# A new order of scores, copies and exponentials in an attention loop that keeps TensorE full

## The chip, the cores and the metric

The kernel runs on one core of a Trainium2 chip. The metric is device time in microseconds (us) of one execution, as the median of several.

## What is computed

Two transformer-like layers on an input x of 8 x 512 tokens with 256 channels, all in 32 bits:

```python
xn = layernorm(x)
x = x + attention(xn) + expert_choice_ffn(xn)       # first layer
xn = layernorm(x)
x = x + gelu_memory_read(xn) + top4_block_ffn(xn)   # second layer
```

The change lies in the first layer's attention, with 16 heads of width 64:

```python
q, k = rmsnorm(x @ Wq), rmsnorm(x @ Wk);  v = x @ Wv
gate = softplus(k . u_n / 8)
bias = -dist(i, j) * slope(head) * gate(j)          # -inf above the diagonal
y = softmax(q k^T / 8 + bias) v;  out = y @ Wproj
```

and in the expert FFN that is woven into the same loop: for each of 32 experts, 256 channels of its merged tokens go through `gelu(m @ w1 + b1) @ w2 + b2`.

## The kernel before

The program has a stage that routes tokens (to about 88 us of the trace), the attention loop (to about 1173 us) and the second layer. The function `attend` holds the attention loop. It makes 64 turns; turn s handles one pair of heads (h = 0 and 1) of one batch element, eight turns to an element. Each engine has its own list of instructions in program order, and semaphores tie the lists together: nothing is planned at run time.

The work of one pair is spread over several turns. In turn s TensorE does, in this order:

- `scores_3(s)`: scores of query chunk 3 (128 queries against 512 keys) for both heads; a product of qT and kT and, on top, one of qaug and kaug that adds the bias.
- `turn_p0(s-1)`: ten 128x128 transposes of the softmaxed scores `prob` of the pair before, head 0, into the banks bR.
- `project(s+2, 0)`: q, k, v of token chunk 0 for the pair after next (six matmuls of 386 columns into a bank of bQ).
- `turn_p1(s-1)`: the ten transposes of head 1; they wait till ScalarE and VectorE have copied head 0's out of bR.
- `turn_hidden` in turns with s%4 >= 2 (two transposes of an expert's hidden layer, after ScalarE's Gelu).
- `project(s+2, 1)`, then `scores_210(s)`: chunks 1, 2 and 0, with 256, 384 and 128 keys.
- `values(s-1)`: 16 matmuls of probT and v; it waits for all copies of probT.
- `hidden` in turns with s%4 < 2, `expert_output` in the others; 16 short matmuls each.
- `project(s+2, 2)`, `turn_q`, `turn_k`, `turn_aug` for pair s+1, `project(s+2, 3)`.
- in every eighth turn, `output` for the batch element that is complete (64 matmuls).

VectorE's `lows` write the masked scores, negated, from PSUM into `prob`, with the minimum of each row; each `low` counts up the semaphore `maxed`. ScalarE takes the exponential in place in `exps`, which also sums the row. VectorE multiplies by the reciprocal in `divide`, in two halves. `copy_p` moves transposed blocks from PSUM to probT: two of three blocks per head on ScalarE (signals pt0_A and pt1_A), one on VectorE (pt0_D and pt1_D). `square`, `mean_square`, `rsqrt`, `newton_step`, `gate_input`, `norm` and `gate` make the RMS norm and the gate for pair s+1. `gelu` in turns with s%4 == 2 works on the hidden layers of two experts and loads a table of ScalarE before and after. `take_raw` empties the projections out of bQ.

Eight PSUM banks are shared: bQ two, bR three (the last one is bY, too), bS three. `order` gives each tile of scores (chunk, head) its number in low, den and rec, and `place` its bank in bS and column. The kernel before adds bQ[0] to bS as a fourth bank, so that `scores(1)` waits for `take_raw` (raw_D), and in turns 62 and 63 for the jobs of `prepare`, which turn the second layer's weights in bQ (signal prep_done). bX, the bank of the experts' products, is bS[2].

Of the kernel before, what the change touches and what calls it, by code (L numbers as in the profile page):

```python
# [574 lines left out]
def attend(nc, t, out, g):  # L575
# [18 lines left out]
    with ExitStack() as ctx:  # L594
# [43 lines left out]
        bX = bS[2]  # L638
        bS = bS + [bQ[0]]
        order = [(c, h) for c in (3, 1, 2, 0) for h in range(2)]  # L640
        place = {(3, 0): (0, 0), (3, 1): (1, 0), (1, 0): (2, 0), (1, 1): (3, 0),
                 (2, 0): (1, 0), (2, 1): (0, 0), (0, 0): (1, 3 * P), (0, 1): (0, 3 * P)}
# [67 lines left out]
        with nc.Block() as block:  # L710
# [72 lines left out]
            def _(eng):  # L783
# [31 lines left out]
                def scores_3(s):  # L815
                    eng.wait_ge(maxed.sem, maxed.at(s - 1))
                    scores(3)

                def scores_210(s):
# [4 lines left out]
                    eng.wait_ge(raw_D.sem, raw_D.at(s + 2 if s + 2 < NTURN else NTURN - 1))  # L824
                    for n in jobs_at.get((s, 1), ()):
                        eng.wait_ge(prep_done.sem, prep_done.at(n))
                    scores(1)
                    eng.wait_ge(maxed.sem, maxed.at(s, 2))
                    if ends_in(s) is not None:
                        eng.wait_ge(hidT_done.sem, hidT_done.at(ends_in(s)))  # L830
                    scores(2)
# [64 lines left out]
                def turn_hidden(m, s):  # L896
                    eng.wait_ge(maxed.sem, maxed.at(s, 1))
                    eng.wait_ge(hid_done.sem, hid_done.at(m // 2))
                    for f in range(NF):
                        p = eng.transpose(bS[0][:, f * P:(f + 1) * P], hid[:, m % 2, f * P:(f + 1) * P], ident[:, :])  # L900
                    p.then_inc(pe_hT.sem, 1)

                def expert_output(m, s):
                    eng.wait_ge(maxed.sem, maxed.at(s, 4))
# [46 lines left out]
                for s in range(NTURN + 1):  # L951
# [12 lines left out]
                    prepare(s, 0)  # L964
                    if s > 0:
                        turn_p1(s - 1)
                    if ends_in(s) is not None:
                        turn_hidden(ends_in(s), s)
# [3 lines left out]
                    if s < NTURN:  # L972
                        scores_210(s)
                    if s > 0:
                        values(s - 1)
                    if begins_in(s) is not None:
                        hidden(begins_in(s), s)
                    if ends_in(s) is not None:
                        expert_output(ends_in(s), s)
                    if s < NTURN:  # L980
                        eng.wait_ge(maxed.sem, maxed.at(s, 4))
# [3 lines left out]
                    if s + 1 < NTURN:  # L985
                        turn_q(s + 1)
                        turn_k(s + 1)
                        turn_aug(s + 1)
                    if s + 2 < NTURN:
# [8 lines left out]
            def _(eng):  # L998
# [82 lines left out]
                for s in range(NTURN + 1):  # L1081
                    if s + 1 < NTURN:
                        square(s + 1)
                    if s > 0:
                        copy_p(s - 1, 0, 0)
                        copy_p(s - 1, 0, 2)
                    if s % 4 == 2:
                        gelu(s // 4)
                    elif s < NTURN:
                        exps(s, 3)  # L1090
                    prepare(s, 0)
                    if s > 0:
                        copy_p(s - 1, 1, 0)
                        copy_p(s - 1, 1, 2)
                    if s + 1 < NTURN:
                        rsqrt(s + 1)
                    if s % 4 == 2:
                        exps(s, 3)
                    prepare(s, 1)
                    if s + 2 < NTURN:  # L1100
                        take_raw(s + 2, 1)
                    if s + 1 < NTURN:
                        gate(s + 1)
                    if s < NTURN:
# [17 lines left out]
            def _(eng):  # L1122
# [47 lines left out]
                def lows(s, c):  # L1170
# [3 lines left out]
                    for h in range(2):  # L1174
                        i, at = place[c, h]
                        k = order.index((c, h))
                        eng.wait_ge(pe_s.sem, pe_s.at(s, {3: k + 1, 1: k + 1, 2: 8, 0: 8}[c]))
# [5 lines left out]
                def divide(s, half):  # L1183
# [3 lines left out]
                    for h in range(2):  # L1187
                        for c in ((3, 1), (2, 0))[half]:
# [13 lines left out]

                def add_bias(m):
# [5 lines left out]
                def copy_hidden(m):  # L1209
                    eng.wait_ge(pe_hT.sem, pe_hT.at(m))  # L1210
                    eng.wait_ge(pe_eo.sem, pe_eo.at(m - 1))
                    eng.tensor_copy(hidT[:, :, :], bS[0][:, 0:FW].rearrange("p (f q) -> p f q", f=NF)).then_inc(hidT_done.sem, 1)
# [501 lines left out]
```

## Time and profile before

| | |
|---|---|
| time, median of 3 runs | 1488.64 us (1487.67 to 1489.51) |
| profiled execution | 1487.67 us, its span 1485.9 us |
| TensorE busy | 1414.3 us, 95% of the span, 9680 matmuls |
| VectorE busy | 990.7 us, 67% |
| ScalarE busy | 914.2 us, 62% |
| GpSimd busy | 165.5 us, 11% |
| chain that ended last | TensorE 88%, ScalarE 4%, VectorE 1%, waiting for nothing shown 1% |
| DMA | 122.90 MB, mean 83 GB/s |

The span is what the profiler saw from the first to the last instruction; the execution's time is a little more. Busy time is the time in which an engine had an instruction running. PE stands for TensorE, DVE for VectorE, ACT for ScalarE, POOL for GpSimd. In the order of time, a row gives the start, the time that the merged instructions took, the engine, the line of the kernel, the operation and its tiles, the count, and in brackets how long the engine was idle before it and what ended that. Instructions on one engine overlap a little, so the difference of two starts says more than the duration. PEclk is the granted clock of TensorE as a share of 2.4 GHz; 0.50 is its lower level of 1.2 GHz.

### The profile page before, as it was taken

The numbers are of one execution on the slowest core, as the hardware profiler recorded it, in microseconds if no ns is written. First come the engines' busy times: TensorE is split into PE (matmuls) and PEld (weight loads), VectorE is DVE, ScalarE is ACT, GpSimd is POOL, SyncE is SP. The second block draws the span as 40 slices with busy tenths as digits, with TensorE's granted clock in tenths as the row PEclk, the third lists the DMA queues.
The fourth block names the chain that finished last, engine by engine and source line by source line (L and its number), as shares of the span: only waits on it lengthen the run. The fifth ranks groups of instructions, "written<-read, shape, count | busy, mean of one in ns | idle before, by whom it ended". The sixth has DMA issues, their size and how long they took to land.

```text
span 1485.9 us, 28161 instructions
## 1 busy us (share of the span) xinstructions
PE 1414.3 (95%) x9680; PEld 1089.7 (73%) x9680; DVE 990.7 (67%) x3164; ACT 914.2 (62%) x2292; POOL 165.5 (11%) x559
## 2 busy tenths in 40 slices
PE   3779999999999999999999999999998899999998
PEld 2566778777877877777777778777775778878787
DVE  5837885888587678757876885878587544444442
ACT  4637785878588577848866784877577433333332
POOL 4501110111011101101110110111011000000000
PEclk9779999999999999999999999999999999999999
DMA  5542322232223222323231322222230311111100
GB/s 202 193 161 79 99 94 80 80 121 71 93 67 108 83 85 76 114 67 102 96 98 61 99 94 80 80 97 84 75 94 6 87 39 40 40 39 40 39 15 29
DMA packets 88303, 122.90 MB, mean 83 GB/s; under 512 B 8561, under 2 KB 74466, under 8 KB 88162
## 3 DMA queue, kind: packets, MB, share of 16 engines
q1 hardware_dynamic: 85554, 116.35, 24.4%
q10 hardware_dynamic: 2608, 4.76, 0.9%
q8 instruction: 78, 1.28, 0.4%
q14 instruction: 63, 0.52, 0.1%
HBM read 101.69 MB, written 19.40 MB: 81 GB/s over the span
## 4 chain that ended last, share of the span: by engine, by line
PE 88%; ACT 4%; DVE 1%; issue 1%; DMA 0%; SPq 0%; ACTq 0%; DVEq 0%
PE at L797 18%; PE at L806 11%; PE at L882 10%; PE at L1467 8%; PE at L857 8%; PE at L923 7%; PE at L1503 6%; PE at L811 3%; PE at L892 2%; PE at L909 2%; PE at L849 2%; PE at L837 2%; PE at L1486 2%; PE at L842 2%; ACT L1063 1%; ACT probT L1054 1%
## 5 line engine op out<-in xcount | busy, mean ns | idle before, releaser
L1045 ACT ACTIVATE prob<-prob,low 128x512 f32<-128x512 f32 (+3 forms) x512 | 280.6, 550 | 70.5 <-DVE low L1178 70.5
L1178 DVE CUSTOM_DVE_ANT_0 prob<-at,mask 128x512 f32<-128x512 f32 (+3 forms) x512 | 220.4, 486 | 78.7 <-PE at L811 78.7
L1054 ACT ACTIVATE probT<-at 128x512 f32<-128x512 f32 (+1 forms) x256 | 131.5, 540 | 123.1 <-PE at L857 123.0
L806 PE MATMUL at<-kT,qT 64*128 64x512 f32 (+3 forms) x1024 | 194.0, 460 | 8.8 <-DVE up_lo L1231 5.0
L797 PE MATMUL at<-w_hi,cT_lo 128*128 128x386 f32 x512 | 197.3, 385 | 5.1 <-DVE area_raw L1127 4.3
L797 PE MATMUL at<-w_hi,cT_hi 128*128 128x386 f32 x512 | 174.8, 342 | 0.0
L797 PE MATMUL at<-w_lo,cT_hi 128*128 128x386 f32 x512 | 174.7, 341 | 0.0
L857 PEld LDWEIGHTS at<-ident,prob 128*128 128x128 f32 x1280 | 142.4, 141 | 40.0 <-issue 36.8
L857 PE MATMUL at<-ident,prob 128*128 128x128 f32 x1280 | 164.4, 275 | 2.1 <-DVE prob L1191 1.9
L1191 DVE TENSOR_SCALAR prob<-prob,rec 128x512 f32<-128x512 f32 (+3 forms) x512 | 163.3, 383 | 4.5
L882 PE MATMUL at<-probT,v 128*64 128x512 f32 (+3 forms) x1024 | 152.8, 440 | 0.1
L811 PE MATMUL at<-kaug,qaug 64*128 64x512 f32 (+3 forms) x512 | 142.9, 554 | 0.0
L882 PEld LDWEIGHTS at<-probT,v 128*64 128x64 f32 x1024 | 68.2, 137 | 74.0 <-issue 59.8
L806 PEld LDWEIGHTS at<-kT,qT 64*128 64x128 f32 x1024 | 84.5, 188 | 51.4 <-issue 40.2
L797 PEld LDWEIGHTS at<-w_hi,cT_lo 128*128 128x128 f32 x512 | 97.8, 191 | 32.0 <-DVE low L1178 20.2
L1007 ACT ACTIVATE area_raw<-at 128x386 f32<-128x386 f32 x192 | 93.8, 489 | 35.2 <-PE at L797 33.5
L923 PE MATMUL at<-w_proj,area_y 128*128 128x256 f32 x512 | 112.2, 379 | 0.0
L923 PEld LDWEIGHTS at<-w_proj,area_y 128*128 128x128 f32 x512 | 97.0, 190 | 12.8
L797 PEld LDWEIGHTS at<-w_lo,cT_hi 128*128 128x128 f32 x512 | 98.4, 192 | 0.0
L797 PEld LDWEIGHTS at<-w_hi,cT_hi 128*128 128x128 f32 x512 | 97.6, 191 | 0.0
L1045 ACT ACTIVATION_READ_ACCUMULATOR prob<-prob,low 128x1 f32 x512 | 96.0, 187 | 0.0
L1653 DVE TENSOR_TENSOR hT_lo<-area_y,hT_hi 128x512 fp32r<-128x512 f32 x64 | 44.3, 692 | 67.5 <-ACT hT_hi L1560 67.3
(216 smaller groups left out, 2563.4 us busy)
## 6 DMA issues: line engine op xcount, KB each, us to landing
area_w<-in_L_ffn_w SPq DMA_DIRECT2D x64, 1024.0 KB, 5.6
bias<-in_L_ffn_w SPq DMA_DIRECT2D x160, 32.0 KB, 3.7
x_in<-in_L_attn_x SPq DMA_DIRECT2D x8, 512.0 KB, 5.8
xr<-in_L_attn_x SPq DMA_DIRECT2D x8, 512.0 KB, 4.0
eo_d<-eo SPq DMA_DIRECT2D x32, 128.0 KB, 1.8
x_d<-xr SPq DMA_DIRECT2D x8, 512.0 KB, 2.9
area_raw<-x_d SPq DMA_DIRECT2D x8, 512.0 KB, 4.0
out<-area_raw SPq DMA_DIRECT2D x8, 512.0 KB, 2.9
```

Of the source, the lines that this page charges most:

```text
L797: m = eng.matmul(bQ[n % 2][:, 0:W], a[:, (j // HP) % 2, k, n * P:(n + 1) * P], w[:, k, j % HP, :], start=start, stop=(k == KC - 1 and a is ...
L806: eng.matmul(bS[i][:, at:at + (c + 1) * P], qT[rows, c * P:(c + 1) * P], kT[rows, 0:(c + 1) * P], start=True, stop=False)
L811: m = eng.matmul(bS[i][:, at:at + (c + 1) * P], qaug[rows, c * P:(c + 1) * P], kaug[rows, 0:(c + 1) * P], start=False, stop=True)
L857: m = eng.transpose(bR[i][:, at:at + P], prob[s % 2][h][:, off[c] + kc * P:off[c] + (kc + 1) * P], ident[:, :])
L882: m = eng.matmul(bY[h * D:(h + 1) * D, kc * P:T], v[:, s % 3, kc, h * D:(h + 1) * D], probT[h][:, offT[kc]:offT[kc + 1]], start=(kc == 0), ...
L923: m = eng.matmul(bQ[n % 2][:, 0:C], yT[:, h, n * P:(n + 1) * P], w_proj[:, h, :], start=(h == 0), stop=(h == HP - 1))
L1007: eng.activation(raw[:, j % 2, n, :], bQ[n % 2][:, 0:W], ACT.Copy).then_inc(raw_A.sem, 1)
L1045: eng.activation(sl, sl, ACT.Exp, scale=-1.0, bias=low[:, i:i + 1], accum_out=den[:, i:i + 1]).then_inc(exp_done.sem, 1)
L1054: eng.activation(probT[h][:, x:y], bR[i][:, 0:y - x], ACT.Copy).then_inc(done.sem, 1)
L1178: eng.tensor_tensor_reduce(out=prob[s % 2][h][:, off[c]:off[c + 1]], in0=bS[i][:, at:at + (c + 1) * P], in1=mask[:, (NT - 1 - c) * P:T], s ...
L1191: p = eng.tensor_scalar(sl, sl, rec[:, k:k + 1], None, ALU.mult)
L1467: m = eng.matmul(bank[:, :], w[:, k, :], x[:, b % 2, k, :], start=start, stop=(k == KC - 1 and w is hi and x is xT_hi))
```

## The change

The change writes the lists of the three engines in another order, and gives the tiles of scores other banks. No instruction is dropped and none added.

- Banks: bS has three banks again, bX is bS[0], and the transposes of `turn_hidden` go to bX. The tiles are numbered by chunks 3, 2, 1, 0.
- TensorE: `scores(2)` moves between `project(s+2, 0)` and `turn_p1`; it waits for the first low of chunk 3. `scores(1)` and `scores(0)` stay after `project(s+2, 1)` and wait for three lows. `scores_3` takes over the waits for the bias add of `hidden` and for `eo_done`. `hidden` and `turn_hidden` move ahead of `values`; `expert_output` moves between `turn_aug` and `project(s+2, 3)`.
- ScalarE: `gelu` moves ahead of the copies of head 0; `exps(s, 3)` then comes in every turn after those copies; `exps(s, 2)` moves between `rsqrt` and the copies of head 1; `gate` comes ahead of `take_raw(s+2, 1)`; `copy_y` comes between `exps(s, 1)` and `exps(s, 0)`.
- VectorE: `lows(s, 2)` moves between `mean_square` and `copy_p(s-1, 1)`; `add_bias` and `copy_hidden` come after the last lows, ahead of `divide`, whose halves are chunks 3 and 2, then 1 and 0.

The diff, cut to its core:

```diff
-        bX = bS[2]
-        bS = bS + [bQ[0]]
-        order = [(c, h) for c in (3, 1, 2, 0) for h in range(2)]
-        place = {(3, 0): (0, 0), (3, 1): (1, 0), (1, 0): (2, 0), (1, 1): (3, 0),
-                 (2, 0): (1, 0), (2, 1): (0, 0), (0, 0): (1, 3 * P), (0, 1): (0, 3 * P)}
+        bX = bS[0]
+        order = [(c, h) for c in reversed(range(NT)) for h in range(2)]
+        place = {(3, 0): (0, 0), (3, 1): (1, 0), (2, 0): (2, 0), (2, 1): (0, 0),
+                 (1, 0): (1, 0), (1, 1): (2, 0), (0, 0): (1, 2 * P), (0, 1): (2, 2 * P)}
...
                 def scores_3(s):
                     eng.wait_ge(maxed.sem, maxed.at(s - 1))
-                    scores(3)
-
-                def scores_210(s):
                     if begins_in(s - 1) is not None:
                         eng.wait_ge(biased.sem, biased.at(begins_in(s - 1)))
                     if s > 1 and ends_in(s - 1) is not None:
                         eng.wait_ge(eo_done.sem, eo_done.at(ends_in(s - 1)))
-                    eng.wait_ge(raw_D.sem, raw_D.at(s + 2 if s + 2 < NTURN else NTURN - 1))
-                    for n in jobs_at.get((s, 1), ()):
-                        eng.wait_ge(prep_done.sem, prep_done.at(n))
+                    scores(3)
+
+                def scores_2(s):
+                    eng.wait_ge(maxed.sem, maxed.at(s, 1))
+                    scores(2)
+
+                def scores_10(s):
+                    eng.wait_ge(maxed.sem, maxed.at(s, 3))
                     scores(1)
-                    eng.wait_ge(maxed.sem, maxed.at(s, 2))
-                    if ends_in(s) is not None:
-                        eng.wait_ge(hidT_done.sem, hidT_done.at(ends_in(s)))
-                    scores(2)
                     scores(0)
...
                 def turn_hidden(m, s):
-                    eng.wait_ge(maxed.sem, maxed.at(s, 1))
+                    eng.wait_ge(maxed.sem, maxed.at(s, 4))
...
                     prepare(s, 0)
+                    if s < NTURN:
+                        scores_2(s)
                     if s > 0:
                         turn_p1(s - 1)
-                    if ends_in(s) is not None:
-                        turn_hidden(ends_in(s), s)
                     if s + 2 < NTURN:
                         project(s + 2, 1)
                     prepare(s, 1)
                     if s < NTURN:
-                        scores_210(s)
-                    if s > 0:
-                        values(s - 1)
+                        scores_10(s)
                     if begins_in(s) is not None:
                         hidden(begins_in(s), s)
                     if ends_in(s) is not None:
-                        expert_output(ends_in(s), s)
-                    if s < NTURN:
-                        eng.wait_ge(maxed.sem, maxed.at(s, 4))
+                        turn_hidden(ends_in(s), s)
+                    if s > 0:
+                        values(s - 1)
...
                         turn_aug(s + 1)
+                    if ends_in(s) is not None:
+                        expert_output(ends_in(s))
...
                         square(s + 1)
+                    if s % 4 == 2:
+                        gelu(s // 4)
                     if s > 0:
                         copy_p(s - 1, 0, 0)
                         copy_p(s - 1, 0, 2)
-                    if s % 4 == 2:
-                        gelu(s // 4)
-                    elif s < NTURN:
+                    prepare(s, 0)
+                    if s < NTURN:
                         exps(s, 3)
-                    prepare(s, 0)
+                    if s + 1 < NTURN:
+                        rsqrt(s + 1)
+                    if s < NTURN:
+                        exps(s, 2)
                     if s > 0:
                         copy_p(s - 1, 1, 0)
                         copy_p(s - 1, 1, 2)
+                    prepare(s, 1)
                     if s + 1 < NTURN:
-                        rsqrt(s + 1)
-                    if s % 4 == 2:
-                        exps(s, 3)
-                    prepare(s, 1)
+                        gate(s + 1)
                     if s + 2 < NTURN:
                         take_raw(s + 2, 1)
-                    if s + 1 < NTURN:
-                        gate(s + 1)
                     if s < NTURN:
                         exps(s, 1)
-                        exps(s, 2)
-                        exps(s, 0)
                     if s > 0:
                         copy_y(s - 1)
                     prepare(s, 2)
+                    if s < NTURN:
+                        exps(s, 0)
...
                     prepare(s, 0)
+                    if s < NTURN:
+                        lows(s, 2)
                     if s > 0:
                         copy_p(s - 1, 1)
-                    if ends_in(s) is not None:
-                        copy_hidden(ends_in(s))
...
                         lows(s, 1)
-                        lows(s, 2)
                         lows(s, 0)
+                    if begins_in(s) is not None:
+                        add_bias(begins_in(s))
+                    if ends_in(s) is not None:
+                        copy_hidden(ends_in(s))
                     if s < NTURN:
                         divide(s, 0)
-                    if begins_in(s) is not None:
-                        add_bias(begins_in(s))
```

## Rows read from the trace of the kernel before

**Rows 1.** One batch element: length; busy PE, PEld, DVE, ACT, POOL (count); PEclk, DMA

```profile
508.00:641.00 133.00, 131.84 (x970) 100.68 (x969) 99.42 (x330) 95.92 (x255) 14.50 (x60) 1.00 0.27 89
```

**Rows 2.** Order of time on TensorE, turn with s%4 = 1

```profile
581.79 1.13 PE L806 MATMUL at<-kT,qT 64*128 64x512 f32 x4
...
585.28 1.25 PE L857 MATMUL at<-ident,prob 128*128 128x128 f32 x10
...
587.53 0.70 PE L806 MATMUL at<-kT,qT 64*128 64x256 f32 x4
...
588.18 0.81 PE L806 MATMUL at<-kT,qT 64*128 64x384 f32 x4
...
589.00 0.39 PE L806 MATMUL at<-kT,qT 64*128 64x128 f32 x4
...
589.38 2.38 PE L882 MATMUL at<-probT,v 128*64 128x512 f32 x16
591.69 1.07 PE L892 MATMUL at<-area_w,tok 128*32 128x256 f32 x16
592.69 0.45 PE L797 MATMUL at<-w_hi,cT_lo 128*128 128x386 f32 x1
...
596.31 1.13 PE L806 MATMUL at<-kT,qT 64*128 64x512 f32 x4
```

**Rows 3.** The same in the two turns behind it

```profile
601.53 0.41 PE L900 MATMUL at<-ident,hid 128*128 128x128 f32 x2 [0.46 <-ACT hid L1063]
...
612.06 1.13 PE L806 MATMUL at<-kT,qT 64*128 64x512 f32 x4
...
626.82 1.13 PE L806 MATMUL at<-kT,qT 64*128 64x512 f32 x4
```

**Rows 4.** Order of time on ScalarE in the turn of rows 2

```profile
582.41 1.06 ACT L1013 ACTIVATE area_sq<-area_raw 128x1024 f32<-128x1024 f32 x1
...
584.81 0.71 ACT L1045 ACTIVATE prob<-prob,low 128x512 f32<-128x512 f32 x1
...
586.22 0.96 ACT L1054 ACTIVATE probT<-at 128x512 f32<-128x512 f32 x2
587.41 0.22 ACT L1017 ACTIVATE lnv<-ssq 128x16 f32<-128x16 f32 x1 [0.23 <-DVE ssq L1134]
...
587.88 0.49 ACT L1007 ACTIVATE area_raw<-at 128x386 f32<-128x386 f32 x1
```

**Rows 5.** Order of time on VectorE in the same turn

```profile
587.29 0.55 DVE L1201 COPY probT<-at 128x384 f32<-128x384 f32 x1
...
590.78 0.55 DVE L1178 CUSTOM_DVE_ANT_0 prob<-at,mask 128x384 f32<-128x384 f32 x1
```

**Rows 6.** ScalarE's groups by shape, 242 to 1040 us: busy, mean ns, idle before

```profile
L1045 ACT ACTIVATE prob<-prob,low 128x384 f32<-128x384 f32 x96 | 57.6, 600 | 0.0
L1054 ACT ACTIVATE probT<-at 128x512 f32<-128x512 f32 x96 | 56.8, 592 | 100.4 <-PE at L857 100.3
```

**Rows 7.** Order of time on ScalarE around Gelu, turn with s%4 = 2

```profile
599.46 1.28 ACT L1063 ACT_TABLE_LOAD   x1
600.75 0.63 ACT L1063 ACTIVATE hid<-hid 128x512 f32<-128x512 f32 x1
...
602.70 0.60 ACT L1054 ACTIVATE probT<-at 128x512 f32<-128x512 f32 x1
```

**Rows 8.** Order of time on TensorE, first turn, turns 62 and 63

```profile
116.81 1.94 PE L892 MATMUL at<-area_w,tok 128*32 128x256 f32 x16 [2.61 <-DVE low L1178]
...
1139.74 1.22 PE L806 MATMUL at<-kT,qT 64*128 64x256 f32 x4 [4.99 <-DVE up_lo L1231]
...
1157.26 0.71 PE L806 MATMUL at<-kT,qT 64*128 64x256 f32 x3 [2.10 <-DVE downT_lo L1231]
```

**Rows 9.** Busy time and clock, behind the first wait and in turn 64

```profile
116.80:120.00 3.20, 3.19 (x20) 1.93 (x21) 3.16 (x14) 2.70 (x12) 0.78 (x4) 0.50 0.12 9
1165.10:1170.70 5.60, 3.67 (x33) 3.57 (x33) 4.47 (x11) 3.33 (x8) 0.52 (x1) 1.00 0.08 26
```

More of the change, by code:

```diff
@@ L896, in turn_hidden, with expert_output @@
                 def turn_hidden(m, s):
-                    eng.wait_ge(maxed.sem, maxed.at(s, 1))
+                    eng.wait_ge(maxed.sem, maxed.at(s, 4))
                     eng.wait_ge(hid_done.sem, hid_done.at(m // 2))
                     for f in range(NF):
-                        p = eng.transpose(bS[0][:, f * P:(f + 1) * P], hid[:, m % 2, f * P:(f + 1) * P], ident[:, :])
+                        p = eng.transpose(bX[:, f * P:(f + 1) * P], hid[:, m % 2, f * P:(f + 1) * P], ident[:, :])
                     p.then_inc(pe_hT.sem, 1)
-                def expert_output(m, s):
-                    eng.wait_ge(maxed.sem, maxed.at(s, 4))
+                def expert_output(m):
                     eng.wait_ge(hidT_done.sem, hidT_done.at(m))
@@ L978, in _ @@
                     if ends_in(s) is not None:
-                        expert_output(ends_in(s), s)
-                    if s < NTURN:
-                        eng.wait_ge(maxed.sem, maxed.at(s, 4))
+                        turn_hidden(ends_in(s), s)
+                    if s > 0:
+                        values(s - 1)
                     if s + 2 < NTURN:
@@ L1176, in lows @@
                         k = order.index((c, h))
-                        eng.wait_ge(pe_s.sem, pe_s.at(s, {3: k + 1, 1: k + 1, 2: 8, 0: 8}[c]))
+                        eng.wait_ge(pe_s.sem, pe_s.at(s, 8 if c < 2 else k + 1))
                         eng.tensor_tensor_reduce(
@@ L1187, in divide @@
                     for h in range(2):
-                        for c in ((3, 1), (2, 0))[half]:
+                        for c in ((3, 2), (1, 0))[half]:
                             k = order.index((c, h))
@@ L1201, in copy_p, with copy_hidden @@
                     eng.tensor_copy(probT[h][:, x:y], bR[1][:, 0:y - x]).then_inc(done.sem, 1)
+                def copy_hidden(m):
+                    eng.wait_ge(pe_hT.sem, pe_hT.at(m))
+                    eng.wait_ge(pe_eo.sem, pe_eo.at(m - 1))
+                    eng.tensor_copy(hidT[:, :, :], bQ[1][:, 0:FW].rearrange("p (f q) -> p f q", f=NF)).then_inc(hidT_done.sem, 1)
                 def add_bias(m):
@@ L1211, in copy_hidden @@
                     eng.wait_ge(pe_eo.sem, pe_eo.at(m - 1))
-                    eng.tensor_copy(hidT[:, :, :], bS[0][:, 0:FW].rearrange("p (f q) -> p f q", f=NF)).then_inc(hidT_done.sem, 1)
+                    eng.tensor_copy(hidT[:, :, :], bX[:, 0:FW].rearrange("p (f q) -> p f q", f=NF)).then_inc(hidT_done.sem, 1)
                 def copy_expert_output(m):
```

## The prediction

> **What bounds the kernel now.** I read the table of the 40 slices and of the engines first, then the windows of one batch, then the order of time of each engine through four turns, and the waits last. In a batch of eight turns in the middle, TensorE is busy 131.84 of 133.00 us at full clock, VectorE 99.4 and ScalarE 95.9 [rows 1]. So each microsecond that TensorE newly waits is added to the end, and there is next to nothing to win: no edit takes an instruction away.
>
> I call a turn s with s%4 below 2 (it holds `hidden`) a begin turn, one with s%4 = 2 (ScalarE runs `gelu` in it) a gelu turn, and one with s%4 = 3 a last turn. Time within a turn counts from the start of `scores(3)` on TensorE. A begin turn takes 14.52 us (581.79 to 596.31) without one wait [rows 2]. The gelu turn takes 15.75 (596.31 to 612.06) and the last turn 14.76 (612.06 to 626.82) [rows 2, 3]. The last turn's extra 0.24 is `turn_hidden`; the gelu turn's other 0.99 is waiting, of which the 0.46 for Gelu's output is one [rows 3].
>
> **What the order becomes.** On TensorE the pieces of a turn are the same. Three things move that matter.
>
> 1. `scores(2)` comes between `project(s+2, 0)` and `turn_p1`, and `hidden` or `turn_hidden` comes ahead of `values`.
> 2. On ScalarE `exps(s, 2)` comes between `rsqrt` and `copy_p(s-1, 1, ...)`. The chain to `values` through probT1 gets longer by it.
> 3. On ScalarE `gelu` comes ahead of all `copy_p`, where it came after the first two.
>
> **Begin turns, cost 0.** `turn_p1` starts at 3.49 now [rows 2] and is due at 3.49 + 0.82 (`scores(2)`, 588.18 to 589.00) = 4.31. `values` is due at 7.59 + 1.00 for `hidden` = 8.59 [rows 2]. Is ScalarE ready? It ends `rsqrt` at 6.09 (587.88), since `rsqrt` waits until 5.62 for the mean square of VectorE, which nothing moves [rows 4]. VectorE then goes to `lows(s, 2)` at 5.50, where it now copies probT (587.29), and its first tile is done 0.55 later, at 6.05 [rows 5]; so `exps(s, 2)` starts at 6.09 and takes 2 x 0.60 [rows 6], and the two copies take 0.96 [rows 4]: 8.25. From a result of ScalarE to TensorE it takes 0.15 (Gelu ends at 601.38, its reader starts at 601.53) [rows 3, 7]. 8.40 is before 8.59: hidden, with a cover of 0.2. `scores(1)` and `scores(0)` wait for the low of tile 5 at 6.05; they are due at 6.56 (0.82 later than 587.53) [rows 2]: hidden, by 0.5. If both covers fail by a little, say 0.3 in each of the 32 begin turns, that is 10 us.
>
> **Last turns, +0.57.** `values` is due at 7.59 + 0.24 for `turn_hidden` = 7.83; the copies are there at 8.40 as above. TensorE waits 0.57, and 14.76 becomes 15.33. Nothing later in the turn takes this back, as TensorE is the full engine.
>
> **Gelu turns, +1.25.** ScalarE's square ends 1.68 into the turn [rows 4] and `gelu` with its two table loads takes 3.24 (599.46 to 602.70) [rows 7], so it ends at 4.92. The first copy takes 0.59 [rows 6], so the first wait of `turn_p1` ends at 5.51 + 0.15 = 5.66 where TensorE came at 4.31: it waits 1.35. Behind the copies (0.96, to 5.88) ScalarE has `exps(s, 3)` (1.41), `rsqrt` (0.47) and `exps(s, 2)` (1.20), then the copies for `values` (0.96) [rows 4, 6]: 9.92, at TensorE 10.07. TensorE is there at 7.83 + 1.35 = 9.18 and waits 0.89. The turn takes 14.52 + 0.24 + 1.35 + 0.89 = 17.00 against 15.75. In place of the old waits (0.99) stand 2.24.
>
> **The waits that look bad and cost nothing.** `scores(3)` now waits for `eo_done` of the turn before, as bX shares a bank with it. TensorE issues `expert_output` ahead of `project(s+2, 3)`, some 1.2 us before the turn ends, and VectorE's last `divide` is over about then; the bias add is done by about 0.4 us before the next `scores(3)` (an estimate from the same chain: in the last turn `divide` ends near 14.5, the add near 14.9, the turn at 15.33). Queued behind it on VectorE is only `lows(s, 3)`, which needs `scores(3)` anyway. If it failed, an add of 0.4 in 31 turns would be 12 us. `divide` in another split (3,2 then 1,0), the later `exps(s, 0)` and the loads of the DMA queue have more than a microsecond before anyone needs them.
>
> **The two ends, -10.1.** With `bQ[0]` no longer a fourth bank of scores, `scores(1)` need not wait for the weight preparation in turns 62 and 63. These waits are 4.99 and 2.10 now, and each is followed by matmuls at half clock; the first turn has one of 2.61 ahead of `hidden` (for the fourth low, which VectorE reaches only after `norm`; after the change it reaches it before), also followed by half clock [rows 8]. Upper bound: the three waits, 9.70, and about 1.6 for the clock behind each (3.2 us at 0.50 [rows 9]), 14.5. Lower bound: half of the waits, 4.9, because turn 62 is a gelu turn whose ScalarE chain becomes the bound and turn 63 then waits for `exps(s, 0)`. Following the three engines' queues I get 2.6 for the first turn, 3.5 and 4.0 for the last two: 10.1.
>
> **Sum.** Fifteen pairs of gelu and last turn lie outside these ends: 15 x (1.25 + 0.57) = 27.3. The profiled execution took 1487.67 us (span 1485.9; the 1.8 around it stay as they are): 1487.67 + 27.3 - 10.1 = 1504.9. The median of the runs is 0.97 above the profiled one, so 1505.8, or 1506.
>
> **TensorE's clock.** New waits of 1.35 and 0.89 stand in a gelu turn. The rows show half clock (0.50 for 3.2 us) after TensorE had been idle 2.61 us, and full clock (1.00) in a stretch of 5.6 us in which it worked only 3.67, most of it on transposes, and was idle for 1.9 [rows 8, 9]. I take no fall. The Trainium skill ("TensorE: Matmul & The Clock Gate", Part 4) says that transposes don't count as busy for the gate in the way other matmuls do. By that, the 1.35 of waiting and the ten transposes behind it would be one long pause, and the clock would fall in each gelu turn. The stretch of transposes at 1.00 speaks against it here.
>
> **The rivals.**
>
> *The clock falls in each gelu turn.* For it: half clock followed the pauses of 2.61, 4.99 and 2.10 us, and two pauses lie close together here. Against: the stretch at 1.00 above. Price 1.6 each, 15 x 1.6 = 24: 1530.
>
> *The begin turns lose too.* The cover at `values` is 0.2, thin against waits inferred to 0.1. Price 0.3 x 32 = 10: 1516. Nothing in the rows makes a copy later than 8.25, so it needs a slower release than 0.15.
>
> *Faster: probT1 is in time for `values` in gelu and last turns.* Then the last turns cost nothing and the gelu turns 1.25 - 0.89 = 0.36, 15 x 0.36 = 5.4, and the ends give 10.1: 1488.6 + 5.4 - 10.1 = 1484. It decides once a pair costs under 10.1 / 15 = 0.67. For it: ScalarE is idle from 4.43 to 5.62, and if `rsqrt` came earlier all would. Against: its start hangs on VectorE's mean square behind `take_raw` behind `project(s+2, 0)`, which stay where they are.
>
> *The change makes no difference:* gains at the ends at their upper bound 14.5 and a pair at 1.0 cancel: 1489.
>
> **How the numbers follow.** Forecast 0.63 (1498 to 1513: the ends between 4.9 and 14.5, each of the two turns 0.1 off either way), begin turns lose too 0.15, clock 0.11, faster 0.07, no difference 0.04. The range 1496 to 1524 holds the first two. Two kernels within 0.2% (3 us) can't be told apart: faster 0.07, same 0.04, slower 0.89.
>
> **What would show it.** Begin turns at 14.5 us; gelu turns near 17.0 with one wait of TensorE ahead of the first transposes of `turn_p1` (1.35, for ScalarE's probT) and one ahead of `values` (0.9); last turns near 15.3 with one of 0.6 ahead of `values`; a batch near 136.6 where it was 133.0; no wait for `up_lo` or `downT_lo`. I would be wrong if `scores(3)` waits for the expert's bias add, if the granted clock of a gelu turn is below 1, or if ScalarE's order hides `gelu` in another way.

## The result and the profile after

| | before | after |
|---|---|---|
| median of 4 runs | 1488.16 us (1485.82 to 1489.51) | 1524.45 us (1522.12 to 1527.57) |
| ratio | 1 | 1.0251, 95% interval 1.0226 to 1.0277 |
| profiled execution, its span | 1487.67, 1485.9 us | 1521.72, 1520.0 us |

The change costs 2.5%. The forecast was 1506, 1.2%, by itself 1498 to 1513; 1524.45 lies above that and just above the wide range 1496 to 1524. The sign is right, the size is half of what came. One of the twelve executions of the kernel of experiment 2 took 1787.78 us at a granted clock of 0.74 and is left out of its median.

The engines and one batch element (length, then busy time of PE, PEld, DVE, ACT, POOL with counts, PEclk, DMA share, GB/s), to be read beside [rows 1]:

```profile
PE 1440.8 (95%) x9680; PEld 1086.6 (71%) x9680; DVE 991.7 (65%) x3164; ACT 912.1 (60%) x2292; POOL 163.6 (11%) x559
508.28:646.79 138.51, 135.45 (x969) 100.37 (x968) 99.36 (x328) 95.81 (x254) 14.30 (x60) 1.00 0.26 86
```

The batch is 5.5 us longer than in [rows 1]. VectorE and ScalarE are busy as before, while TensorE is busy 3.6 us more with the same matmuls. So 3.6 of the 5.5 are not waiting. The clock is 1.00 throughout this batch.

The same order of time on TensorE as [rows 2] and [rows 3]: a begin turn from 599.31, the gelu turn from 614.18, the last turn from 631.24 (start, duration, idle before and what ended it):

```profile
599.31 1.13 PE L805 MATMUL at<-kT,qT 64*128 64x512 f32 x4
...
602.90 0.92 PE L805 MATMUL at<-kT,qT 64*128 64x384 f32 x4
...
603.92 1.31 PE L854 MATMUL at<-ident,prob 128*128 128x128 f32 x10
604.99 0.42 PE L796 MATMUL at<-w_hi,cT_lo 128*128 128x386 f32 x1
...
607.25 1.07 PE L889 MATMUL at<-area_w,tok 128*32 128x256 f32 x16
608.25 2.38 PE L879 MATMUL at<-probT,v 128*64 128x512 f32 x16
...
614.18 1.13 PE L805 MATMUL at<-kT,qT 64*128 64x512 f32 x4
...
619.87 1.28 PE L854 MATMUL at<-ident,prob 128*128 128x128 f32 x10 [1.01 <-ACT probT L1050]
...
624.12 2.37 PE L879 MATMUL at<-probT,v 128*64 128x512 f32 x16 [0.50 <-ACT probT L1050]
...
628.46 0.60 PE L846 MATMUL at<-ident,ag 128*68 128x128 f32 x4
628.99 1.07 PE L905 MATMUL at<-area_w,hidT 128*32 128x256 f32 x16
...
631.24 1.13 PE L805 MATMUL at<-kT,qT 64*128 64x512 f32 x4
...
639.21 0.44 PE L897 MATMUL at<-ident,hid 128*128 128x128 f32 x2
639.66 2.38 PE L879 MATMUL at<-probT,v 128*64 128x512 f32 x16
...
646.79 1.13 PE L805 MATMUL at<-kT,qT 64*128 64x512 f32 x4
```

Three things are to be seen. The begin turn has no wait and takes 14.87 us where it took 14.52. The two waits of the gelu turn are the ones forecast, each about 0.35 shorter than forecast. And the last turn, 15.55 us, has no wait large enough to be marked.

Turns of a kind have the same length within 0.2 us, but for the seven begin turns that hold `output` (28.4 before, 28.7 after, also 0.33 more). So the loop can be summed by turns (start to start of `scores(3)`; the costs are sums of the rows, not of the rounded lengths):

| | before | after | number | cost |
|---|---|---|---|---|
| begin turn | 14.53 | 14.86 | 31 | +10.0 |
| gelu turn | 15.75 | 17.07 | 15 | +19.8 |
| last turn | 14.78 | 15.55 | 15 | +11.5 |
| turn 0 / 62 / 63 | | | | -2.8 / -2.0 / -1.5 |

Turn 1 to the start of turn 62 is 41.3 longer, and with -6.3 at the ends the loop is 35.0 longer. The spans differ by 34.1: the loop starts 1.2 later, although the code ahead of it is the same, and what follows it is 2.1 shorter. That start moves from 89.6 us (before) and 90.7 (after) to 97.0 in one of the kernels below, so medians carry some noise that turns don't.

The two ends of the loop, beside [rows 8], the first for turn 1, the second for turn 63:

```profile
121.41 1.13 PE L805 MATMUL at<-kT,qT 64*128 64x512 f32 x4 [0.63 <-DVE qT L1164]
...
1187.67 2.08 PE L805 MATMUL at<-kT,qT 64*128 64x512 f32 x4 [3.40 <-DVE eo L1219]
```

The waits of 4.99, 2.10 and 2.61 are gone as forecast, but turn 62 has waits of 1.58 and 0.91 for probT and ends in a new one of 3.40 for the expert's bias add. The matmuls behind that one run at half clock (0.50 in the next 3.3 us): 2.08 where they take 1.13.

### The profile page after: what moved, and what is told of

It reads as the page before. It is cut to its first block, busy times and chain, and to the rows that moved or that the text cites. A ratio compares the mean times of both kernels' runs of the same rounds, so it can differ in the third digit from the quotient of the medians.

```text
span 1520.0 us, 28001 instructions
## 1 busy us (share of the span) xinstructions
PE 1440.8 (95%) x9680; PEld 1086.6 (71%) x9680; DVE 991.7 (65%) x3164; ACT 912.1 (60%) x2292; POOL 163.6 (11%) x559
## 4 chain that ended last, share of the span: by engine, by line
PE 81%; ACT 8%; issue 3%; DVE 1%; ACTq 0%; DVEq 0%
PE at L796 17%; PE at L879 10%; PE at L805 9%; PE at L854 8%; PE at L1469 8%; PE at L919 7%; PE at L1505 6%; ACT prob L1041 2%; PE at L889 2%; PE at L905 2%; ACT probT L1050 2%; PE at L1488 2%; PE at L810 2%; PE at L834 2%; PE at L839 2%
## 5 line engine op out<-in xcount | busy, mean ns | idle before, releaser
L1041 ACT ACTIVATE prob<-prob,low 128x512 f32<-128x512 f32 (+3 forms) x512 | 281.7, 553 | 28.7 <-DVE low L1174 26.9
L1174 DVE CUSTOM_DVE_ANT_0 prob<-at,mask 128x512 f32<-128x512 f32 (+3 forms) x512 | 224.9, 486 | 111.7 <-PE at L810 111.6
L805 PE MATMUL at<-kT,qT 64*128 64x512 f32 (+3 forms) x1024 | 198.5, 470 | 5.3 <-DVE eo L1219 3.4
L854 PEld LDWEIGHTS at<-ident,prob 128*128 128x128 f32 x1280 | 138.5, 142 | 79.3 <-issue 78.7
L854 PE MATMUL at<-ident,prob 128*128 128x128 f32 x1280 | 168.3, 279 | 17.8 <-ACT probT L1050 16.7
L879 PEld LDWEIGHTS at<-probT,v 128*64 128x64 f32 x1024 | 74.6, 136 | 91.5 <-issue 74.4
L805 PEld LDWEIGHTS at<-kT,qT 64*128 64x128 f32 x1024 | 78.0, 185 | 55.1 <-issue 50.9
```

The source lines that it names most:

```text
L805: eng.matmul(bS[i][:, at:at + (c + 1) * P], qT[rows, c * P:(c + 1) * P], kT[rows, 0:(c + 1) * P], start=True, stop=False)
L854: m = eng.transpose(bR[i][:, at:at + P], prob[s % 2][h][:, off[c] + kc * P:off[c] + (kc + 1) * P], ident[:, :])
L879: m = eng.matmul(bY[h * D:(h + 1) * D, kc * P:T], v[:, s % 3, kc, h * D:(h + 1) * D], probT[h][:, offT[kc]:offT[kc + 1]], start=(kc == 0), ...
L1041: eng.activation(sl, sl, ACT.Exp, scale=-1.0, bias=low[:, i:i + 1], accum_out=den[:, i:i + 1]).then_inc(exp_done.sem, 1)
L1174: eng.tensor_tensor_reduce(out=prob[s % 2][h][:, off[c]:off[c + 1]], in0=bS[i][:, at:at + (c + 1) * P], in1=mask[:, (NT - 1 - c) * P:T], s ...
```

## The experiments

"Before" and "after" are the two kernels above. Ratios are to the kernel before on the same chip.

**1. The split of the scores alone.** The kernel before, with `scores(0)` taken out of `scores_210` to where the kernel after has `scores(2)`, between `project(s+2, 0)` and `turn_p1`:

```diff
-                    scores(0)
...
+                    if s < NTURN:
+                        eng.wait_ge(maxed.sem, maxed.at(s, 2))
+                        scores(0)
```

> The kernel before, with one thing of the change: a piece of scores is taken out of the middle of the turn and put between project(s+2, 0) and turn_p1 (chunk 0 here, as the banks of the kernel before allow it without a new wait). No engine's work changes. Theory A (TensorE's pieces cost by their neighbours: a block of scores with 64 rows between two blocks with 128 rows costs an entrance and an exit, 0.34 us a turn in the changed kernel): begin turns go from 14.52 to between 14.7 and 14.9, the time from 1488 to between 1500 and 1510. Theory B (the pieces have fixed lengths, as the prediction had it, and the 0.34 in the changed kernel are waits for lows or copies that the profile does not show as such): begin turns stay at 14.5, the time within 2 us of before.

1498.42 us, ratio 1.0069 (1.0044 to 1.0094). Begin turns 14.88, last turns 15.11, gelu turns 15.75 as before. The order of time on TensorE of a begin turn with no wait in it:

```profile
574.52 1.13 PE L806 MATMUL at<-kT,qT 64*128 64x512 f32 x4
...
578.10 0.49 PE L806 MATMUL at<-kT,qT 64*128 64x128 f32 x4
578.34 0.31 PE L811 MATMUL at<-kaug,qaug 64*128 64x128 f32 x2
578.58 1.31 PE L856 MATMUL at<-ident,prob 128*128 128x128 f32 x10
...
589.38 1.13 PE L806 MATMUL at<-kT,qT 64*128 64x512 f32 x4
```

The split costs the begin turn 0.35 though the piece has only 128 keys. In [rows 2] the same `scores(0)` stands behind other scores and takes 0.38 to the next piece; here it takes 0.48. The rest lies in the pieces around it. No wait shows in the turn, and VectorE and ScalarE keep their order. In gelu turns the piece fills the wait for Gelu, so it costs nothing there; one of 0.28 for a low of the scores, ahead of `expert_output`, stands in that turn instead.

**2. The other moves of a gelu turn alone.** The kernel before with `turn_hidden` behind `project(s+2, 1)` and `copy_y` ahead of `exps(s, 0)`:

```diff
-                    if ends_in(s) is not None:
-                        turn_hidden(ends_in(s), s)
...
+                    if ends_in(s) is not None:
+                        turn_hidden(ends_in(s), s)
```

> The kernel before with the two orders of the change that shorten a wait of the gelu turn, and none of the others: turn_hidden comes after project(s+2, 1), so that it doesn't wait for Gelu, and copy_y comes ahead of exps(s, 0), so that turn_aug doesn't wait for it. If these two waits are all that is between 15.75 and 14.76 (0.71 ahead of turn_hidden and 0.28 ahead of turn_aug), gelu turns come to 14.8 and the time falls by 0.95 x 16 = 15, to 1473. Rival: scores(2) now waits for the copy of the hidden layer, which comes about when it is due, and what is won ahead of turn_hidden is lost there: only 0.28 x 16 = 4.5, to 1484.

1488.78 us, ratio 0.9997 (0.9978 to 1.0015). No difference, where 1473 or 1484 was expected: the gelu turn gets 0.13 shorter (15.62), the last turn 0.12 longer (14.90) without a wait. The wait for Gelu is gone, and the same turn has another, not the one that the rival named:

```profile
606.42 0.38 PE L900 MATMUL at<-ident,hid 128*128 128x128 f32 x2
...
611.61 1.07 PE L909 MATMUL at<-area_w,hidT 128*32 128x256 f32 x16 [0.52 <-DVE low L1179]
```

`expert_output` waits for a low of the scores, which VectorE reaches behind `norm`, and `norm` waits for ScalarE's late `rsqrt`. So in this kernel, and in that of experiment 1, which has a wait in the same place, ScalarE's queue, late by Gelu, bounds the turn although TensorE's pieces stand in another order.

**3. Gelu back.** The kernel after, with Gelu behind all four copies of probT, and in gelu turns the copies of head 1, then `rsqrt`, `exps(s, 3)` and `exps(s, 2)`:

```diff
-                    if s % 4 == 2:
-                        gelu(s // 4)
                     if s > 0:
                         copy_p(s - 1, 0, 0)
                         copy_p(s - 1, 0, 2)
+                    if s % 4 == 2:
+                        gelu(s // 4)
...
+                    if s > 0:
+                        copy_p(s - 1, 1, 0)
+                        copy_p(s - 1, 1, 2)
```

> The changed kernel, with ScalarE's gelu, exps(s, 3), rsqrt and copies of head 1 in the order of before (exps(s, 2) behind them). TensorE's order stays the changed one. Theory A (order of ScalarE costs the waits ahead of turn_p1 and values, 1.01 and 0.50 shown in gelu turns and about 0.2 in last turns, and the neighbours cost the rest): gelu turns from 17.06 to 15.4, last turns from 15.55 to 15.35, begin turns stay at 14.86; 29 us less, 1495. Theory B (ScalarE's order makes all of the loss, begin turns included): below 1485, with begin turns at 14.5.

1507.93 us, ratio 1.0138 (1.0114 to 1.0163), 13 us above what was expected. The gelu turn takes 16.29 where 15.4 was expected. With both waits for probT gone, two smaller ones take their place:

```profile
620.39 0.60 PE L846 MATMUL at<-ident,ag 128*68 128x128 f32 x4 [0.20 <-ACT area_y L1055]
...
623.67 1.09 PE L805 MATMUL at<-kT,qT 64*128 64x512 f32 x3 [0.41 <-DVE eo L1221]
```

The second is the wait of `scores(3)` for the expert's bias add, which the prediction had priced at nothing. It does not show in the gelu turn of the kernel after, where 1.51 of waiting stand ahead of it. The last turns fall by 0.1 only, to 15.45: the rest of their loss is not ScalarE's order.

**4. `exps(s, 2)` behind the copies of head 1, alone.** The kernel after with

```diff
-                    if s < NTURN:
-                        exps(s, 2)
                     if s > 0:
                         copy_p(s - 1, 1, 0)
                         copy_p(s - 1, 1, 2)
+                    if s < NTURN:
+                        exps(s, 2)
```

> The changed kernel with exps(s, 2) behind the copies of head 1, gelu still ahead of everything. By the prediction's chain, the wait ahead of values goes (0.50 in gelu turns, 0.2 in last turns) and the 1.0 ahead of turn_p1 stays: 0.7 x 15.5 = 11 us less, 1513; gelu turns 16.55, last turns 15.35, begin turns 14.86. Rival: the wait ahead of values is for VectorE's copy or for the products' own queue, then nothing changes (1524).

1511.3 us, ratio 1.0151 (1.0114 to 1.0188). The gelu turn takes 16.50, 0.57 less, and the last turn 15.45, 0.1 less:

```profile
612.76 1.13 PE L805 MATMUL at<-kT,qT 64*128 64x512 f32 x4
...
618.46 1.28 PE L854 MATMUL at<-ident,prob 128*128 128x128 f32 x10 [1.01 <-ACT probT L1050]
...
621.76 0.44 PE L897 MATMUL at<-ident,hid 128*128 128x128 f32 x2
622.13 2.38 PE L879 MATMUL at<-probT,v 128*64 128x512 f32 x16
...
629.25 1.13 PE L805 MATMUL at<-kT,qT 64*128 64x512 f32 x4
```

The first wait stays at 1.01 and the one ahead of `values` is gone: `turn_hidden` takes its own 0.37 up to `values`. So the two waits have two causes, as the prediction had it: Gelu ahead of the copies, and `exps(s, 2)` ahead of the second pair.

**5. The banks of the last turns alone.** The kernel before with `prepare(s, 1)` of turns 62 and 63 behind the scores, on all three engines:

```diff
-                    for n in jobs_at.get((s, 1), ()):
+                    for n in jobs_at.get((s, 0), ()):
...
-                    prepare(s, 1)
+                    if s == NTURN:
+                        prepare(s, 1)
...
+                    if s < NTURN:
+                        prepare(s, 1)
```

> The kernel before, with the weight preparation of slot 1 in turns 62 and 63 (prepare(s, 1)) moved from ahead of the scores to behind them on all three engines; everything else stays. The waits of 4.99 and 2.10 us on TensorE ahead of scores(1) should go, and the half clock behind them (1.6 each). If these waits are what the ends cost, the time falls by 7 to 10 us, to between 1477 and 1480. Rival: the two turns are bound by VectorE and ScalarE anyway, and the wait moves to the transposes or the copy of the hidden layer: less than 3 us, as the changed kernel gained only 3.6 us in these turns.

1486.06 us, ratio 0.9972 (0.9953 to 0.9990): a small gain, 4 us where 7 to 10 or less than 3 was expected. In place of the 4.99 and the 2.10 stand four waits in the two turns: 0.99 for a low, 1.52 for `up_lo`, 1.05 for `downT_lo`, and

```profile
1148.79 0.76 PE L942 MATMUL at<-ident,w1n 128*128 128x128 f32 x4 [3.12 <-DVE backT L1238]
```

**6. Experiment 3 with `expert_output` ahead of `turn_q`** instead of behind `turn_aug`, to have the bias add sooner:

```diff
+                    if ends_in(s) is not None:
+                        expert_output(ends_in(s))
...
-                    if ends_in(s) is not None:
-                        expert_output(ends_in(s))
```

> The changed kernel with ScalarE's old order as in the run a_act, and with expert_output between project(s+2, 2) and turn_q. In a_act scores(3) waited 0.41 for the expert's bias add behind each gelu turn, and turn_aug stood 0.18 longer before expert_output than before a projection. Theory: both go, in gelu turns 0.6 and in last turns 0.2, 12 us less than a_act (1507.9): 1496. Rival: VectorE's chain (ScalarE's gate, lows, two divides) is what is late in the gelu turn, so that the wait of scores(3) only turns into one for kT or qT: 1504 or more.

1522.01 us, ratio 1.0194 (1.0166 to 1.0222), worse than experiment 3 and than both forecasts. At the end of gelu turns (16.54) the wait for `eo` is still there and longer, 0.53 for 0.41. Last turns (16.00), which had none in experiment 3, now end in one, too. Gelu turns also have a new wait of 0.48, ahead of `expert_output`, for VectorE's copy of the hidden layer. First the start of `scores(3)`, then VectorE's copy of q just ahead of it, in the last turn of this kernel:

```profile
649.53 1.09 PE L805 MATMUL at<-kT,qT 64*128 64x512 f32 x3 [0.51 <-DVE eo L1221]
```

```profile
647.17 0.75 DVE L1166 TENSOR_SCALAR qT<-at,q_scale 128x512 f32<-128x512 f32 x1 [1.40 <-PE at L834]
...
648.97 0.41 DVE L1221 TENSOR_TENSOR eo<-at,bias 128x256 f32<-128x256 f32 x1
```

In experiment 3 the copy of q waits 0.27. Here the transposes of q come later by the length of `expert_output`, VectorE waits 1.40 for them, and the bias add is queued behind that copy and the second half of `divide`. The product was early, but its reader was not.

**7. Gelu first alone.** The kernel before with `gelu` ahead of `copy_p(s-1, 0, 0)`:

```diff
+                    if s % 4 == 2:
+                        gelu(s // 4)
                     if s > 0:
                         copy_p(s - 1, 0, 0)
                         copy_p(s - 1, 0, 2)
-                    if s % 4 == 2:
-                        gelu(s // 4)
-                    elif s < NTURN:
+                    if s % 4 != 2 and s < NTURN:
```

> The kernel before with one edit: in gelu turns ScalarE runs gelu ahead of the copies of head 0. Theory (prediction's chain): turn_p1 is due 3.49 into the turn and the first copy is there at 5.66, TensorE waits 2.2 where it waited 0.71 ahead of turn_hidden, and turn_aug's 0.28 may stay: gelu turns from 15.75 to between 16.9 and 17.2, the rest unchanged; 16 x 1.2 to 1.5 = 19 to 24 us more, 1507 to 1511. Rival: Gelu starts earlier and so turn_hidden and the chain of norm come earlier by as much; then less than 8 us.

1515.87 us, ratio 1.0165 (1.0136 to 1.0193), more than the 1507 to 1511 expected. Nine of the fifteen gelu turns take 16.8 to 17.0, six of them 18.4 to 18.6. All have the same wait of about 2.0. Ten transposes behind it, first in one of the long turns, then in one of the short ones:

```profile
479.24 2.02 PE L857 MATMUL at<-ident,prob 128*128 128x128 f32 x10 [2.02 <-ACT probT L1054]
...
753.40 1.28 PE L857 MATMUL at<-ident,prob 128*128 128x128 f32 x10 [2.02 <-ACT probT L1054]
```

The window behind the first has the granted clock 0.57, that behind the second 1.00:

```profile
479.24:482.00 2.76, 2.76 (x14) 2.76 (x15) 0.83 (x2) 1.45 (x5) 0.00 (x0) 0.57 0.03 6
```

**8. Gelu between the copies of head 0 and head 1.** The kernel after with

```diff
-                    if s % 4 == 2:
-                        gelu(s // 4)
                     if s > 0:
                         copy_p(s - 1, 0, 0)
                         copy_p(s - 1, 0, 2)
+                    if s % 4 == 2:
+                        gelu(s // 4)
```

> The changed kernel with gelu behind the copies of head 0, and exps(s, 3), rsqrt and exps(s, 2) still ahead of the copies of head 1. Theory (it is ScalarE's sum ahead of the copies of head 1 that counts, wherever gelu stands): the wait of 1.0 ahead of turn_p1 goes and the one ahead of values grows from 0.5 to about 2.0: gelu turns 17.3, the time 1524 to 1528, no gain. Rival (gelu's place is the cost by itself): gelu turns lose the 1.0, 16 us less, 1508.

1550.81 us, ratio 1.0398 (1.0369 to 1.0427), where 1524 to 1528 was expected. The gelu turn takes 17.66 in three cases and about 19.3 in twelve. One wait of 2.13 has replaced two short ones, and the matmuls behind it run at half clock (4.02 us where they take 2.37 in the kernel after):

```profile
641.45 4.02 PE L879 MATMUL at<-probT,v 128*64 128x512 f32 x16 [2.13 <-ACT probT L1050]
```

```profile
641.40:645.50 4.10, 4.05 (x17) 2.01 (x17) 3.26 (x16) 1.73 (x7) 1.11 (x6) 0.58 0.00 0
```

The wait came out as worked out (2.0), and the surplus of 1.6 in a turn is the clock; the turns at full clock take 17.66 where 17.3 was expected.

**9. A second split.** The kernel after with `scores(0)` as a block of its own, too, ahead of `project(s+2, 0)`, and `lows(s, 0)` behind `lows(s, 2)`; the tiles of chunk 0 get other banks:

```diff
+                    if s < NTURN:
+                        eng.wait_ge(maxed.sem, maxed.at(s, 1))
+                        scores(0)
...
-                    scores(0)
```

> The changed kernel with the scores cut into one piece more: scores(0) leaves scores(1) and goes between turn_p0 and project(s+2, 0); VectorE's lows(0) move up behind lows(2), and the waits follow. The sum of the work stays. Theory A (each block of scores between blocks of 128 rows costs about 0.34 us, whatever its width: 0.34 for chunk 2 in the changed kernel, 0.34 to 0.36 for chunk 0 in b_split): begin turns from 14.86 to 15.2, 31 x 0.34 = 10.5 us more there, and in last and gelu turns, where TensorE waits for probT1 anyway, 0.1 to 0.2 each; in all 12 to 16 us more, 1536 to 1541. Theory B (the 0.34 is something special about the place ahead of turn_p1): begin turns stay at 14.9, the time within 3 us of 1524.

1549.14 us, ratio 1.0393 (1.0373 to 1.0414), more than the 1536 to 1541 expected. The begin turns grow by 0.38 (s%4 = 0, shown here) and 0.42 (s%4 = 1), again without a wait; 0.34 was expected:

```profile
600.20 1.13 PE L805 MATMUL at<-kT,qT 64*128 64x512 f32 x4
...
602.73 0.49 PE L805 MATMUL at<-kT,qT 64*128 64x128 f32 x4
...
604.46 0.92 PE L805 MATMUL at<-kT,qT 64*128 64x384 f32 x4
...
615.44 1.13 PE L805 MATMUL at<-kT,qT 64*128 64x512 f32 x4
```

One block of scores between pieces of 128 rows: 14.53; two: 14.86 to 14.88; three: 15.24 to 15.28. The last turn, at 16.22, loses 0.67 where 0.1 to 0.2 was expected, and now has a marked wait of 0.29 ahead of `values`. The gelu turn, at 17.09, takes the whole split out of its waits.

**10. Experiment 5 with `copy_y` ahead of `exps(s, 0)`.** The second edit puts `exps(s, 0)` behind `copy_y(s - 1)`:

```diff
-                        exps(s, 0)
...
+                    if s < NTURN:
+                        exps(s, 0)
```

> The kernel b_prep (before, with the weight preparation of slot 1 in turns 62 and 63 behind the scores), and copy_y of ScalarE ahead of exps(s, 0) as in the changed kernel. In gelu turns turn_aug waits 0.28 us for copy_y. If that wait goes, 16 x 0.28 = 4.5 us less than b_prep (1486.1, or 0.997 of before): 0.994 of before. Rival: exps(s, 0) gets later by 0.5 and with it the divide, and as in b_both the gelu turn gives back elsewhere what it won: 0.997 again.

1482.97 us, ratio 0.9947 (0.9928 to 0.9966), the fastest kernel here, 8 us under the one before. The ratio is the one expected, but not by the reason given: gelu turns take 15.64, which is 0.11 less and not 0.28, so 15 of them give 1.6 us and not 4. Turn 62 gives another 1.2, at 18.84 where experiment 5 has 20.08 (and the kernel before 21.44); the 3.12 for `backT` is still in it.

**11. GpSimd out of the way in turn 62.** The kernel after, whose GpSimd waits with a memset and two selects until VectorE has done the last `divide` of that turn:

```diff
+                eng.wait_ge(p_done.sem, p_done.at(NTURN - 2, 2))
                 eng.iota(number[:, :], pattern=[[1, NB]], base=0, channel_multiplier=0,
```

> The changed kernel, with one wait more on GpSimd: its memset and two affine_select for the second layer (about 3.2 us, once) start only when VectorE's divides of turn 62 are through. In the changed kernel they run from 1180.5 to 1183.9 us, beside the first divide of turn 62, whose four instructions there take 3.25 us where they take 1.54 in other turns, and scores(3) of turn 63 waits 3.40 for what VectorE does behind them. Theory A (the two engines get in each other's way): the four take 1.5 to 1.6 again, turn 62 falls from 19.42 to about 17.7 and the wait from 3.40 to about 1.7. Theory B (the slow divide has another cause, or the wait hangs on ScalarE): no change of turn 62. The whole time moves less than it scatters, so only the turn counts.

One run: 1515.76 us, beside one of 1495.27 for the kernel before on that chip, so only the turn counts. VectorE and GpSimd in turn 62 of the kernel after:

```profile
1181.55 3.25 DVE L1187 TENSOR_SCALAR prob<-prob,rec 128x512 f32<-128x512 f32 x4
...
1187.10 0.42 DVE L1219 TENSOR_TENSOR eo<-at,bias 128x256 f32<-128x256 f32 x1
```

```profile
1180.52 0.94 POOL L1334 MEMSET sp<- 16x1024 f32 x1
1181.54 1.09 POOL L1337 TENSOR_SCALAR_AFFINE_SELECT sp<-sp 16x1024 f32<-16x1024 f32 x1
1182.70 1.16 POOL L1340 TENSOR_SCALAR_AFFINE_SELECT sp<-sp 16x1024 f32<-16x1024 f32 x1
```

and with GpSimd held back, VectorE and then TensorE:

```profile
1183.00 1.54 DVE L1187 TENSOR_SCALAR prob<-prob,rec 128x512 f32<-128x512 f32 x4
...
1187.41 1.09 PE L805 MATMUL at<-kT,qT 64*128 64x512 f32 x3 [1.69 <-DVE eo L1219]
```

The four multiplications take 1.54 instead of 3.25, the wait for `eo` falls from 3.40 to 1.69, turn 62 from 19.42 to 17.71. So half of that wait was GpSimd's work beside VectorE. The matmuls behind the shorter wait run at full clock (1.00), and from there to the first transposes of turn 64 it takes 12.93 where it took 15.55. The other kernels agree: where the four multiplications meet the two selects (experiments 3, 4, 5, 8 and 9) they take 3.14 to 3.34, and in the kernel before and in experiment 1, where GpSimd is through before they start, 1.41. Of the other half I only read that VectorE has the weight copy (0.68) and the copy of q ahead of the bias add; it was not tried.

## Why the prediction was wrong

Against its own sum the loop and its ends came out so: begin turns 10.0 where it had 0; gelu turns 19.8 for 18.8; last turns 11.5 for 8.6; the ends of the loop -6.3 for -10.1. By the rows the three kinds cost 41.3 where 27.3 was forecast, 14.0 more; with the 3.8 missed at the ends and 0.9 given back outside the loop that is 16.9, and 16.8 lie between 1504.9 and the profiled 1521.72.

**The step that failed: "On TensorE the pieces of a turn are the same", and from it "Begin turns, cost 0".** The pieces are the same; their cost depends on their neighbours. From [rows 2] the prediction took 0.82 for `scores(2)` from its start to that of the next scores. Between `project` and `turn_p1` it takes 1.02 (602.90 to 603.92), and the pieces on both sides are longer by 0.09 and 0.06. Experiment 1 shows that the split costs this by itself, experiment 9 that a further one costs it again (0.38 to 0.42), with 128 keys as with 384. The Trainium skill ("TensorEngine Tiling (Array Packing)", Tiling Modes, Key Properties) says that TensorE drains when its tiling mode changes. The trace agrees in so far as the rows give the scores as 64*128, `values` as 128*64, `hidden` and `expert_output` as 128*32 and the rest as 128 rows and more than 64 columns: a turn of the kernel before changes this shape 6 times, a begin turn of the kernel after 8 times, its gelu and last turns 10 times. An estimate from the lengths is 0.33 / 2 = 0.17 us for a change in begin turns, and 0.67 / 4 = 0.17 in last turns (15.45 in experiment 4, without their wait, for 14.78). Against a pure count stands experiment 2, whose last turns have no more changes and are 0.12 longer. That the mode is the cause, and not something else in such a neighbourhood, was not tried.

**The rival "the begin turns lose too" had the right size, 10 us, and the wrong reason.** It needed late copies at `values`. There is no wait in a begin turn at all; `values` comes at 8.94 there, so the cover grew to 0.5.

**Gelu turns, +1.25, measured +1.32.** The releases came as worked out: the first copy allows `turn_p1` at 5.69 (5.66 forecast), the second pair allows `values` at 9.94 (10.07). But TensorE gets there 0.3 later, so the waits are 1.01 and 0.50 instead of 1.35 and 0.89: the split's cost hides in them. What brings the turn above the forecast is a piece that was not priced: `expert_output` stands behind `turn_aug` now, and `turn_aug` takes 0.53 there (628.46 to 628.99) where it takes 0.35 ahead of `project`. `turn_hidden` was mis-priced, too: between scores and `values` it takes 0.36 to 0.37 (experiment 4), and not the 0.24 that the last turn of [rows 3] gave, where it stands between pieces of 128 rows. By times of start, 14.87 for the begin turn, 1.08 by which `turn_p1` is late, 0.36 for `turn_hidden`, 0.57 for the wait ahead of `values` (what experiment 4 took away) and 0.19 for `expert_output` make 17.07. Of the 1.32 that the turn lost, 0.66 are waits (1.65 for the 0.99 of before) and 0.66 TensorE's own.

**Last turns, +0.57, measured +0.77.** Again the release is right (`values` at 8.42, forecast 8.40) and TensorE later: `turn_hidden` starts at 7.97 and would be through at 8.33. So only about 0.1 of waiting is left, which is what experiment 4 took away: 14.87 + 0.36 + 0.19 + 0.1 = 15.52, near the 15.55. The prediction booked the whole as waiting; all but 0.1 of it was TensorE's own.

**The wait of `scores(3)` for `eo` "costs nothing".** True in turns 1 to 61. In turn 62 it is the 3.40 that ate much of the gain at the end, and experiments 3 and 6 have it at 0.4 to 0.5. In the kernel after, the losses ahead of it kept it hidden.

**The two ends, -10.1, measured -6.3.** 2.8 for the first turn (2.6 forecast) is right; the last two gave 3.5 for 7.5. In turn 62 the bank's wait was replaced by that for `eo`, half of it GpSimd's, and the half clock behind it cost turn 63 about 2.6 more (15.55 for 12.93 in experiment 11). The prediction had named this wait as a sign of being wrong, at 0.4 a turn if it failed, and had put nothing for it into the sum.

**The clock.** No fall in the turns that were forecast: 1.00 in every turn of the batch. The rival's reason, that the 1.01 of waiting and the transposes behind it would act as one long pause, is not borne out. Waits of 2.0 to 2.1, in the gelu turns of experiments 7 and 8, did bring half clock, in 6 and in 12 of 15 turns, and so did the 3.40 at the end of turn 62.

## What to carry to other kernels

Where TensorE is the full engine, a reordering is not free even if no wait appears: compare the busy time of the same matmuls, and price a piece from a row in which it has the same neighbours. When a shortened wait is the aim, read which queue is next in line; in experiments 2, 5 and 8 the moves mostly exchanged one wait for another. A cover that depends on another loss ahead of it is not a cover: it was used up in experiment 3, which mended both waits for probT, though not in experiment 4, which mended one.

## What the runs showed of the hardware

- A block of scores of 64 rows set between pieces of 128 rows made the turn 0.33 to 0.42 us longer, whether it had 128 or 384 keys.
- A single wait of TensorE of 2.0 to 2.1 us put it to half clock in 18 of 30 turns of two kernels, and to full clock again within the same turn (about 1.6 us lost each time); in the same place and with the same length it did not in the other 12. Waits of 1.01 and 0.50 in one turn never did. Behind the 3.40 at the end of turn 62 the clock was 0.50, behind 1.69 in the same place 1.00 (one run).
- GpSimd slowed VectorE with no semaphore between them: VectorE's 512-wide multiplications took 919 ns in the mean beside GpSimd's two selects (the longest 1367), 484 ns without. The memset ended at 1181.46, before the first of them began at 1181.55. The Trainium skill ("VectorE: DVE Perf Modes", Two Vector instructions with no wait between them) names a second read interface of SBUF, the memory on the chip, that VectorE, in its 2-port mode, shares with GpSimd. The rows fit it (3.14 to 3.34 us beside the selects, 1.41 to 1.54 without), but none of them shows in which mode VectorE ran.
